# A macaron block on one core: the preparation in another order, and a step plan with finer entries

## The diff under test

In the first block VectorE takes the statistics of chunk 0 first and part of the slope work behind them; ScalarE makes the two copies of the folded weights; TensorE folds fc1 ahead of the rotary part and appends 10 filler products; the wait for the cleared coefficient tile moves from the start of TensorE's steps to the first use. In the second block the plan has finer entries: two halves per hidden tile and per query or key product, one entry per token tile for gate, value and output products. 158 entries stand in other steps, and some fillers too. In this plan the two halves of every hidden tile and of every query or key product still share a step.

```diff
-            UP, QKV, GATE, ROT, FOLD_IN, FOLD_OUT = range(1, 7)
+            UP, QKV, GATE, FOLD_IN, ROT, FOLD_OUT = range(1, 7)
...
                 for dst, src in loads:
                     act.dma_start(dst, src).then_inc(c_loaded, 16)
                 act.dma_start(pos, consts["pos"].broadcast_to([P, SEQ])).then_inc(pos_loaded, 16)
+                act.wait_ge(fold_turned, 1)
+                copy(w1_t[:, :], bank[1][0:LATENT, :])
+                copy(fc2_t[:, :], bank[5][0:LATENT, 0:P]).then_inc(fold_copied, 1)
                 act.wait_ge(turned_in, UP)
                 copy(w_hi[:, IN_COL:known], bank[0][:, :]).then_inc(high_in, 1)
                 act.wait_ge(turned_in, QKV)
                 copy(w_hi[:, QKV_COL:ROT_COL], bank[4][:, 0:3 * DIM]).then_inc(high_in, 1)
                 act.wait_ge(turned_in, GATE)
                 copy(w_gate[:, 0:EXPERTS], bank[3][:, 0:EXPERTS]).then_inc(high_in, 1)
+                act.wait_ge(turned_in, FOLD_IN)
+                copy(w_hi[:, known:W_COLS], bank[5][:, :]).then_inc(high_in, 1)
                 act.wait_ge(turned_in, ROT)
                 copy(proj_t[:, :], bank[7][:, 2 * P:3 * P])
                 copy(w_hi[:, ROT_COL:IN_COL], bank[7][:, 0:2 * DIM]).then_inc(high_in, 1)
-                act.wait_ge(turned_in, FOLD_IN)
-                copy(w_hi[:, known:W_COLS], bank[5][:, :]).then_inc(high_in, 1)
+                act.wait_ge(turned_in, FOLD_OUT)
+                copy(w_out[:, ST:HT, :], bank[6][:, :].rearrange("p (t n) -> p t n", n=DIM))
                 act.wait_ge(turned, 1)
                 copy(xn_t[:, 0, :], bank[1][:, :]).then_inc(xt_high, 1)
-                act.wait_ge(turned_in, FOLD_OUT)
-                copy(w_out[:, ST:HT, :], bank[6][:, :].rearrange("p (t n) -> p t n", n=DIM))
                 act.wait_ge(down_turned, 1)
                 copy(w_out[:, 0:ST, :], bank[2][:, :].rearrange("p (t n) -> p t n", n=DIM))
                 act.wait_ge(t_loaded, 16 * len(table_loads))
...
                     last = tr(bank[4][:, i * P:(i + 1) * P], raw_qkv[:, i, :], ident[:, :])
                 last.then_inc(turned_in, 1)
                 tr(bank[3][:, 0:EXPERTS], raw_gate[:, :], ident[0:EXPERTS, 0:EXPERTS]).then_inc(turned_in, 1)
+                pe.wait_ge(fold_copied, 1)
+                nc.tensor.matmul(bank[5][:, :], raw_fc1[:, :], w1_t[:, :], start=True, stop=True).then_inc(turned_in, 1)
                 pe.wait_ge(c_loaded, 16 * len(loads))
                 for i in range(2):
                     nc.tensor.matmul(bank[7][:, i * P:(i + 1) * P], raw_qkv[:, i, :], turn[:, :], start=True, stop=True)
                 last = tr(bank[7][:, 2 * P:3 * P], raw_proj[:, :], ident[:, :])
                 last.then_inc(turned_in, 1)
-                pe.wait_ge(fold_copied, 1)
-                nc.tensor.matmul(bank[5][:, :], raw_fc1[:, :], w1_t[:, :], start=True, stop=True).then_inc(turned_in, 1)
                 for t in range(4):
                     last = nc.tensor.matmul(bank[6][:, t * P:(t + 1) * P],
                                             raw_w2[:, 2 * t:2 * t + 2, :].rearrange("l e i -> l (e i)"),
...
                 for t in range(4):
                     last = tr(bank[2][:, t * P:(t + 1) * P], raw_down[:, t * P:(t + 1) * P], ident[:, :])
                 last.then_inc(down_turned, 1)
+                pe.wait_ge(w_ready, 1)
+                for _ in range(WARM_PREPARED):
+                    nc.tensor.matmul(bank[3][:, P:CHUNK], w_hi[:, 0:P], w_hi[:, 0:3 * P], start=True, stop=True)
 
             @block.vector
             def _(dve):
                 v = nc.vector
+                dve.wait_ge(ln_loaded[0], 16)
+                statistics(nc, stats, x_ln[:, 0], 0, norm_step)
+                moments(nc, dve, norm_tiles, 0, norm_step, 0)
                 dve.wait_ge(slope_loaded, 16 * len(slope_loads))
                 v.tensor_scalar(slope16[:, :], slope16[:, :], 8.0, None, ALU.mult).then_inc(prep_v, 1)
-                dve.wait_ge(prep_v, 1)
+                v.tensor_scalar(allowed[:, :], slope_head[:, :], reach[:, 0:1], reach[:, 1:2], ALU.mult, ALU.add).then_inc(prep_v, 1)
+                dve.wait_ge(prep_v, 2)
                 for j in range(GH):
                     rows = slice(BLOCK * j, BLOCK * (j + 1))
                     last = v.tensor_copy(slope[rows, :], slope16[rows, j:HEADS:GH])
                 last.then_inc(prep_v, 1)
-                dve.wait_ge(prep_v, 2)
+                v.tensor_scalar(allowed[:, :], allowed[:, :], SHIFT_LIMIT, None, ALU.min).then_inc(allowed_set, 1)
+                dve.wait_ge(prep_v, 3)
                 v.tensor_copy(slope_hi[:, :], slope[:, :]).then_inc(prep_v, 1)
-                dve.wait_ge(prep_v, 3)
-                v.tensor_tensor(slope_lo[:, :], slope[:, :], slope_hi[:, :], ALU.subtract)
-                v.tensor_scalar(k_add[:, :], slope_hi[:, :], row_sel[:, 0:1], row_sel[:, 2:3], ALU.mult, ALU.add)
-                v.tensor_scalar(q_add[:, :], slope_hi[:, :], row_sel[:, 4:5], None, ALU.mult).then_inc(prep_v, 1)
-                dve.wait_ge(prep_v, 4)
-                v.scalar_tensor_tensor(out=k_add1[:, :], in0=slope_lo[:, :], scalar=row_sel[:, 1:2],
-                                       in1=k_add[:, :], op0=ALU.mult, op1=ALU.add)
-                v.scalar_tensor_tensor(out=q_add1[:, :], in0=slope_lo[:, :], scalar=row_sel[:, 5:6],
-                                       in1=q_add[:, :], op0=ALU.mult, op1=ALU.add).then_inc(rows_set, 1)
-                dve.wait_ge(fold_turned, 1)
-                v.tensor_copy(w1_t[:, :], bank[1][0:LATENT, :])
-                v.tensor_copy(fc2_t[:, :], bank[5][0:LATENT, 0:P]).then_inc(fold_copied, 1)
-                dve.wait_ge(ln_loaded[0], 16)
-                statistics(nc, stats, x_ln[:, 0], 0, norm_step)
-                moments(nc, dve, norm_tiles, 0, norm_step, 0)
-                v.tensor_scalar(allowed[:, :], slope_head[:, :], reach[:, 0:1], reach[:, 1:2], ALU.mult, ALU.add).then_inc(prep_v, 1)
-                dve.wait_ge(prep_v, 5)
-                v.tensor_scalar(allowed[:, :], allowed[:, :], SHIFT_LIMIT, None, ALU.min).then_inc(allowed_set, 1)
-                dve.wait_ge(high_in, UP)
-                v.tensor_tensor(w_lo[:, IN_COL:known], bank[0][:, :], w_hi[:, IN_COL:known], ALU.subtract)
-                dve.wait_ge(high_in, QKV)
-                v.tensor_tensor(w_lo[:, QKV_COL:ROT_COL], bank[4][:, 0:3 * DIM], w_hi[:, QKV_COL:ROT_COL], ALU.subtract)
+                dve.wait_ge(high_in, GATE)
+                v.tensor_tensor(w_gate[:, EXPERTS:2 * EXPERTS], bank[3][:, 0:EXPERTS], w_gate[:, 0:EXPERTS],
+                                ALU.subtract).then_inc(w_ready, 1)
                 dve.wait_ge(rstd_ready[0], 1)
                 for t in range(TILES):
                     last = v.tensor_scalar(xn[:, t, :], x_ln[:, 0, t, :], mean[:, 0, t:t + 1], rstd[:, 0, t:t + 1],
                                            ALU.subtract, ALU.mult)
                 last.then_inc(norm_ready, 1)
-                dve.wait_ge(high_in, GATE)
-                v.tensor_tensor(w_gate[:, EXPERTS:2 * EXPERTS], bank[3][:, 0:EXPERTS], w_gate[:, 0:EXPERTS], ALU.subtract)
+                dve.wait_ge(prep_v, 4)
+                v.tensor_tensor(slope_lo[:, :], slope[:, :], slope_hi[:, :], ALU.subtract)
+                v.tensor_scalar(k_add[:, :], slope_hi[:, :], row_sel[:, 0:1], row_sel[:, 2:3], ALU.mult, ALU.add)
+                v.tensor_scalar(q_add[:, :], slope_hi[:, :], row_sel[:, 4:5], None, ALU.mult).then_inc(prep_v, 1)
+                dve.wait_ge(high_in, UP)
+                v.tensor_tensor(w_lo[:, IN_COL:known], bank[0][:, :], w_hi[:, IN_COL:known], ALU.subtract)
+                dve.wait_ge(high_in, QKV)
+                v.tensor_tensor(w_lo[:, QKV_COL:ROT_COL], bank[4][:, 0:3 * DIM], w_hi[:, QKV_COL:ROT_COL], ALU.subtract)
+                dve.wait_ge(xt_high, 1)
+                v.tensor_tensor(xn_t[:, 1, :], bank[1][:, :], xn_t[:, 0, :], ALU.subtract).then_inc(xt_ready, 1)
+                dve.wait_ge(prep_v, 5)
+                v.scalar_tensor_tensor(out=k_add1[:, :], in0=slope_lo[:, :], scalar=row_sel[:, 1:2],
+                                       in1=k_add[:, :], op0=ALU.mult, op1=ALU.add)
+                v.scalar_tensor_tensor(out=q_add1[:, :], in0=slope_lo[:, :], scalar=row_sel[:, 5:6],
+                                       in1=q_add[:, :], op0=ALU.mult, op1=ALU.add).then_inc(rows_set, 1)
+                dve.wait_ge(high_in, FOLD_IN)
+                v.tensor_tensor(w_lo[:, known:W_COLS], bank[5][:, :], w_hi[:, known:W_COLS], ALU.subtract)
                 dve.wait_ge(high_in, ROT)
-                v.tensor_tensor(w_lo[:, ROT_COL:IN_COL], bank[7][:, 0:2 * DIM], w_hi[:, ROT_COL:IN_COL], ALU.subtract)
+                v.tensor_tensor(w_lo[:, ROT_COL:IN_COL], bank[7][:, 0:2 * DIM], w_hi[:, ROT_COL:IN_COL], ALU.subtract
+                                ).then_inc(w_ready, 1)
                 dve.wait_ge(t_loaded, 16 * len(table_loads))
```

(166 more changed lines are left out.)

163 lines of the change are left out of this document (78 added, 85 removed).

## The computation

```python
x = x + 0.5 * ffn(layernorm(x))
x = x + attn(layernorm(x))          # 16 heads of 8, rotary q and k, ALiBi bias, softmax, projection + bias
x = x + 0.5 * ffn(layernorm(x))

def ffn(x):                         # 8 experts, 2 groups, the best group, 2 experts of it
    scores = sigmoid(x @ gate.T)    # with corr_bias for the choice
    lat = x @ fc1_w.T               # 64 latent channels
    routed = sum over the 2 chosen e of score_e * relu2(lat @ w1[e].T) @ w2[e].T
    return routed @ fc2_w.T + relu2(x @ up_w.T) @ down_w.T
```

## Where the time went without the edit

| | before |
|---|---|
| median of 3 runs | 741.53 us (738.31 to 743.07) |
| the profiled execution's own time | 744.83 us |
| its span | 743.0 us |
| TensorE matmul busy | 693.1 us (93%), 5390 |
| TensorE weight load busy | 373.2 us (50%) |
| VectorE busy | 440.6 us (59%), 1164 |
| ScalarE busy | 541.8 us (73%), 469 |
| GpSimd busy | 203.5 us (27%), 174 |
| granted TensorE clock, mean | 0.978 |

### Its profile

How to read it: one execution, slowest core, us unless ns; L and a number is a source line. 1 busy time by engine, 2 the same in 40 slices (tenths; PEclk the granted TensorE clock), 3 DMA queues, 4 the chain that set the end, 5 groups by cost and what they waited for, 6 DMA issues and landing times. The chain is left out here.

```text
span 743.0 us, 14129 instructions
## 1 busy us (share of the span) xinstructions
PE 693.1 (93%) x5390; PEld 373.2 (50%) x5390; DVE 440.6 (59%) x1164; ACT 541.8 (73%) x469; POOL 203.5 (27%) x174
## 2 busy tenths in 40 slices
PE   4898899999999998999999999999998999998987
PEld 3786544554454444455545444454453444543576
DVE  4578836546767758558377483474644444535554
ACT  2677788767778678768786796877877888787614
POOL 1114423333233332333223223223122211230320
PEclk8799999998999999999999999999999999999999
DMA  8012522021273401205123102032422000010100
GB/s 264 1 30 69 185 73 64 27 86 41 74 180 72 131 26 33 88 7 128 30 63 92 50 19 86 20 93 55 105 48 65 3 4 20 10 50 20 38 16 19
DMA packets 41005, 46.07 MB, mean 62 GB/s; under 512 B 9186, under 2 KB 27210, under 8 KB 40802
## 3 DMA queue, kind: packets, MB, share of 16 engines
q1 hardware_dynamic: 39058, 43.70, 21.5%
q10 hardware_dynamic: 1872, 1.39, 0.6%
HBM read 25.48 MB, written 19.32 MB: 60 GB/s over the span
## 5 line engine op out<-in xcount | busy, mean ns | idle before, releaser
L1494 ACT ACTIVATE weights<-f_scores 128x2048 f32<-128x2048 f32 (+6 forms) x220 | 400.0, 1818 | 110.8 <-PE f_scores L1095 107.4
L1116 PE MATMUL f_acc<-weights,v_res 128*9 128x512 f32 (+7 forms) x1920 | 233.2, 563 | 5.1 <-DVE f_o_out L1888 3.4
L1259 PEld LDWEIGHTS f_bank_o<-w_out,f_hid 128*128 128x128 f32 x928 | 118.3, 192 | 74.1 <-issue 66.1
L1259 PE MATMUL f_bank_o<-w_out,f_hid 128*128 128x128 f32 x928 | 135.5, 286 | 1.5 <-POOL f_hid L1533 0.7
L1095 PE MATMUL f_scores<-q_op,k_full 25*128 25x512 f32 (+10 forms) x1344 | 116.8, 391 | 16.4 <-ACT weights L1494 11.7
L1897 DVE TENSOR_TENSOR weights<-weights,ediag 128x512 f32<-128x512 f32 x128 | 93.4, 732 | 46.1 <-ACT weights L1494 45.3
L1533 POOL TENSOR_TENSOR f_hid<-f_hid,f_relu 128x512 f32<-128x512 f32 x52 | 73.7, 1418 | 158.7 <-DVE f_hid L1760 158.7
L1095 PEld LDWEIGHTS f_scores<-q_op,k_full 25*128 25x128 f32 (+1 forms) x1344 | 56.5, 184 | 79.6 <-ACT weights L1494 50.8
L1533 POOL TENSOR_TENSOR f_hid<-f_relu 128x512 f32<-128x512 f32 x52 | 58.2, 1119 | 135.9 <-ACT f_relu L1409 135.9
L1066 PE MATMUL f_bank_h<-xn_t,w_hi 128*128 128x512 f32 x224 | 83.6, 455 | 3.2 <-DVE xn_t L1649 2.6
L1760 DVE TENSOR_TENSOR f_hid<-f_relu,f_bank_c 128x512 f32<-128x512 f32 x54 | 37.0, 686 | 73.0 <-ACT f_relu L1409 27.5
(11 more groups left out here) (251 smaller groups left out, 738.0 us busy)
## 6 DMA issues: line engine op xcount, KB each, us to landing
q_parts<-f_parts SPq DMA_DIRECT2D x18, 256.0 KB
k_parts<-f_parts SPq DMA_DIRECT2D x18, 256.0 KB
q_op<-q_parts SPq DMA_DIRECT2D x48, 96.0 KB
k_full<-k_parts SPq DMA_DIRECT2D x48, 96.0 KB
o_scratch<-f_o_out SPq DMA_DIRECT2D x124, 18.0 KB
x_ln<-in_L_attn_x_dram SPq DMA_DIRECT2D x8, 256.0 KB, 3.1
rope<-const_rope SPq DMA_DIRECT2D x1, 2048.0 KB, 10.7
x_scratch<-f_res SPq DMA_DIRECT2D x8, 256.0 KB, 2.4
```

The source lines that it names most:

```text
L1116: last = nc.tensor.matmul(acc[BLOCK * j:BLOCK * j + VW, 0:cols], v_res[:, c // HALVES, kt, col:col + VW], weights[:, n % WEIGHTS, j, at:at ...
L1259: last = nc.tensor.matmul(made[:, t * P:(t + 1) * P], hid[:, m, t * P:(t + 1) * P], w_out[:, m, :], start=(m == 0 and t == (2 * side if jo ...
L1494: nc.scalar.activation(weights[:, n % WEIGHTS, :, cols], scores[:, :, cols], ACT.Exp).then_inc(exps_done, 1)
```

## On the chip

Change in run time: -0.49%.

Over 22 runs of each, the changed kernel takes 738.75 us (median; 736.25 to 743.22) and the kernel before 742.9 us (738.31 to 746.31). The ratio is 0.9951, 95% interval 0.9931 to 0.997: 0.5%, about 3.6 us off.

What follows compares the result with a forecast made beforehand. Past the start TensorE was taken to bound the kernel, the start being a chain instead. 1.5 us from the chain, 2.5 from the clock and 1 from the middle gave 5 us off: 736.5 us, range 730 to 742.

Steps and rivals of the forecast that it cites:

- clock term: Start, TensorE at 0.50 clock in 22 to 26 us: fillers can give back the clock, 2.5 us off.
- the chain at the start: First block: statistics first and copies on ScalarE free up to 2.7 us; 1.5 us of it counted in the sum.
- the middle: 300 to 700 us, TensorE idle 15.9 us: a better fit returns 1 us, in either direction easily 3.
- The long stretch is bound by TensorE: Past the start: TensorE bounds the kernel, busy 384.06 of 400 us from 300 to 700 us.
- The chain of the norm: First block: transposes of the norm, at 15.57 us before, come some 2 us earlier; ScalarE's last copy ends near 17 us.
- The fillers would eat most of the chain's gain: End of first block: ten fillers cost 1.8 us of TensorE at full clock, 3.7 at half, and may eat most gain.
- The rival: Long stretch: VectorE and ScalarE late, TensorE idle 4% to 6%, 8 us more, 745 us; slower by over 1%: 0.06.

## Review

### Why the prediction was right in its sum, and where its steps missed

The main cause of the measured 0.5%: with the new first block TensorE enters the second block at full clock, and the ten filler products at its end are what raise that clock, or hold it over the gap between the blocks. With the new first block over the old plan the ratio to before was 0.9965 (0.994 to 0.9989), with the new plan over the old first block 0.9989 (0.9961 to 1.0017), with both 0.9951 (0.9931 to 0.997); with the changed kernel's fillers taken out it was 1.0018 (0.9997 to 1.0039). So without the fillers no gain is left. How they do it shows in the traces: with them the first pair of hidden products took 0.71 us, without them 1.20 us behind 2.65 us of idle time.

The Trainium skill, page "TensorE: Matmul & The Clock Gate", Part 1, says that the gate is at half by default and that activity releases it. The traces agree: with the new first block over the old plan four transposes at 8.6 us took 1.06 us, and four of the same form at 13.8 us took 0.66 us.

The prediction was 736.5 us, 5 us off, with a range of 730 to 742; 738.75 us lies in it, and by the ratio 3.6 us came off. Its clock term held; the chain at the start missed, and the middle hid two larger amounts that nearly cancelled. That the sum came out this near is in part luck. Point by point:

- **The long stretch is bound by TensorE, so a lead at the start passes through it.** Right: with the new first block over the old plan the lead of 5.4 us at 108 us was still whole at the end, where that trace was 10.3 us ahead. The rest came mostly where only the kernel before had a fall of the clock, 2.6 us near 171 us and 1.1 us near 577 us.
- **The chain of the norm would bring 1.5 us, its transposes 2 us earlier.** Missed in the profiled execution: the transposes started at 15.52 us, before at 15.57, and the second block 0.35 us later, not earlier. VectorE's lead of 3.1 us was real, but TensorE reached the transposes only then: the weight folds ahead of them ran at half clock (2.07 us for the first, which took 1.12 us before). The prediction took these folds for newly placed there; they stood ahead of the transposes before as well, and TensorE then waited 1.03 us for VectorE. ScalarE's last copy ended at 18.63 us, not near 17. Where the clock had risen earlier, as in the trace of the new first block over the old plan, the transposes came 1.8 us earlier and the second block 2.2 us. So this term hangs on when the clock rises, which the prediction did not see: it took the start as a chain of VectorE.
- **The fillers would eat most of the chain's gain.** Missed where the clock had risen early: VectorE ended the first block there, and the second started at 17.55 us with the fillers and at 17.62 us without them. In the changed kernel's own trace they did cost something: they ended the block at 19.63 us, 0.36 us behind VectorE, which is all of the 0.35 us by which the second block starts later than before. With one entry of the plan put back (below) they were 0.78 us behind it (20.29 and 19.51 us). In all five traces of the new first block the second starts about 0.45 us after the end of the engine that was last, so I estimate the fillers' cost at these 0.36 and 0.78 us. In the order of the kernel before, where they took 3.55 us, they cost 2.0 us of start and the ratio was 0.9987 (0.9957 to 1.0016).
- **The clock would give back 2.5 us.** The mechanism was right and its size near: 2.9 us of lead at the end of the second chunk's feed-forward part, with a start 0.35 us later, so 3.2 us.
- **The middle would return 1 us, in either direction easily 3.** The sum was about right, 0.6 us, and hid two larger parts. The four traces with the new plan won 2.6 to 3.0 us between 178 and 542 us against the kernel before, the three with the old plan 0.0 to 0.2 us. But the changed kernel lost 3.7 us between 59 and 108 us. One entry did most of that: the first hidden tile of chunk 2 stands ahead of the first score product, waits 0.96 us for the normed chunk, and delays the first exponential by 2.1 us; TensorE idles, its busy time in 72 to 78 us falls from 5.38 to 3.77 us, and its clock falls to half for part of 78 to 92 us (0.76 on the mean, so some 6.7 of 14 us). With that entry alone put back the kernel took 736.91 us, ratio 0.9901 (0.9871 to 0.993), the delay and the fall were gone from the trace, and 0.4 us were lost there.
- **The rival, more idle time in the long stretch.** It did not come there: TensorE was busy 385.31 of 400 us between 300 and 700 us, before 384.06. It came at the passage from the first two chunks to attention, where the prediction had read no row.

What stays open: by the ratios the fillers are worth 5.0 us in the changed kernel, by the traces in which the clock had risen early 1.5 to 2.5 us. The executions traced without fillers took 736.28 us (new plan) and 737.71 us (old plan), less than the medians of their kernels (743.26 and 742.15 us). In the changed kernel without fillers the two fastest of twelve executions had a mean granted clock of 0.991 and 0.995 and the ten others 0.979 to 0.988, so a lower clock goes with what they lose; where in the execution was not seen. Over the old plan the ratio was 0.9988 (0.9961 to 1.0016) without fillers and 0.9965 with them, which does not tell the two apart. And the changed kernel's 22 times fall into eleven of 736.25 to 737.89 us and eleven of 739.62 to 743.22 us; its one trace, 740.80 us, is of the longer ones, and whether the shorter ones lose the 3.7 us behind the first two chunks is not shown.

### What to carry to other kernels

A handful of useless products at the end of a preparation costs little or nothing where another engine ends the block (here 0 to 0.8 us of start), and can be worth more than the reordering around it, if the clock would otherwise be at half behind the gap. When a new schedule moves entries, look first at what now stands ahead of the first instruction of the next stage on the binding engine: here a wait of 0.96 us went with a loss of 3.7 us, 3.3 of which were gone with the entry put back. And a sum that comes out right says nothing of its terms; shifts of the same events in two traces show which of them were large and cancelled.

### What the runs showed of the hardware that was not expected

With the same order of the first block the clock rose in some executions before the weight folds ended and in others only near the fillers: the four transposes of the norm took 0.66 us in three traces and 1.11 us in two, and the second block started at 17.1 to 17.6 us in the first and at 20.1 to 20.7 us in the others. That draw is 3 us, nearly as much as the whole change (3.6 us), and an estimated 0.4 to 0.8 us of it are the fillers, which ended the block in the two traces where the clock rose late. The Trainium skill, page "TensorE: Matmul & The Clock Gate", Part 1, says that the number of matmuls at the slow clock differs from run to run of the same kernel. These traces agree, though each is of another kernel: TensorE's instructions are alike in all five up to the fillers.

The clock column reads 1.00 in the first 18 us of the changed kernel's trace, where four transposes took 1.06 to 1.11 us that take 0.60 to 0.66 us at full clock. At the start of an execution the durations are to be believed, not the column.
